# Fused two-layer transformer: unread matrix products in TensorE's waits, the value projection placed earlier, and a looser wait of the low-rank product

## What was changed

A new function issues products whose results nobody reads. They stand at four places: after each of the two transposes of the first layer norm (8 and 5 products, 512 columns each), ahead of the first transpose of the second layer norm (10 of 512 columns), and after the last query projection, ahead of the first row maxima (3 of 256 columns in full float32). The value projection (`project_v`), with its copy by ScalarE (`v_parts`), moves from between the row maxima to ahead of them. The low-rank product no longer waits for the load of Wf; GpSimd's first addition into Wf waits for that load on a semaphore of its own.

```diff
+    def tensor_occupy(count, out_, stationary, moving):
+        for _ in range(count):
+            pe.matmul(out_, stationary, moving, start=True, stop=True)
...
         x1_transpose(0)
+        tensor_occupy(8, PS[:, SB_ + 1, :], oTh[0][:, 0, 0, :], Woh[0][:, 0, :])
         x1_transpose(1)
+        tensor_occupy(5, PS[:, SB_ + 1, :], oTh[0][:, 0, 0, :], Woh[0][:, 0, :])
         attention_done(pe)
...
         def lora_product(k):
             if k == 0:
-                pe.wait_ge(sem("lora"), 48)
+                pe.wait_ge(sem("lora"), 32)
...
         for m in range(FM - DOWN_LAG, FM):
             for i in range(2):
                 tensor_down(m, i)
+        pe.wait_ge(sem("whole_sum"), 2 * FM)
+        tensor_occupy(10, PS[:, KB, :], inth[:, 0, 0:P], Wdh[:, 0, :])
         x2_transpose(0)
...
         for g in range(G):
             project_q(1, g)
+        project_v(0)
+        project_v(1)
+        pe.wait_ge(sem("klo"), 2 * NT)
+        tensor_occupy(3, PS[:, KB, S:2 * S], wq[:, 0, 0:P], x2T[:, 0, :])
         for i in range(AHEAD):
             row_maxima(i)
             if i == UNIT:
                 max_rows(0)
-                project_v(0)
-            if i == UNIT + 1:
-                project_v(1)
             if i == UNIT + 2:
                 spread_norm()
...
             q_parts(1, g)
+        v_parts()
         max_rows(0)
         output_weights_hi()
-        v_parts()
         norm_spread()
...
         def lora_add(k):
             pool.wait_ge(sem("BA_out"), k + 1)
+            if k == 0:
+                pool.wait_ge(sem("lora_W"), 16)
...
-        sync.dma_start(Wf[:], rows_of(a["ffnWT"])).then_inc(sem("lora"), 16)
+        sync.dma_start(Wf[:], rows_of(a["ffnWT"])).then_inc(sem("lora_W"), 16)
```

## The program it belongs to

```python
x = hidden                                              # one core: [256, 512]
x = _layernorm(x + _L0_attn_ref(x, ...))                # latent attention, 32 heads, top-128 mask
x = _layernorm(x + _L0_ffn_ref(x, ...))                 # 4-bit weights, 1376 inner columns
x = _layernorm(x + _L1_attn_ref(x, Wq, Wk, Wv, Wo, bo)) # 32 query heads of 16, 8 key heads
x = _layernorm(x + _L1_ffn_ref(x, W, A, Bm, mag))

def _L0_ffn_ref(x, ...):
    gate, up = x @ Wg, x @ Wu
    return ((gate * sigmoid(gate) * up) @ Wd).astype(float16)

def _L1_attn_ref(x, Wq, Wk, Wv, Wo, bo):
    q, k, v = x @ Wq.T, x @ Wk.T, x @ Wv.T              # split into heads
    att = softmax(q k^T / sqrt(16))
    return (att v) @ Wo.T + bo

def _L1_ffn_ref(x, W, A, Bm, mag):
    eff_W = W + Bm @ A
    column_norm = sqrt(sum(eff_W * eff_W, axis=1))
    return (x @ W.T + (x @ A.T) @ Bm.T) / column_norm * mag
```

## Baseline

| | before |
|---|---|
| time, median of 3 runs | 325.17 us (324.59 to 329.12) |
| the profiled execution's own time | 328.94 us |
| its span on the slowest core (core 3) | 327.6 us |
| spans of the 8 cores | 319.4 to 327.6 us |
| TensorE busy | 270.4 us (83%) |
| VectorE busy | 218.3 us (67%) |
| ScalarE busy | 154.4 us (47%) |
| GpSimd busy | 120.6 us (37%) |
| mean granted TensorE clock, core 3 | 0.928 |

### Its profile

The page is one execution under the profiler, slowest core; times in us unless marked ns, Lnnn a source line. Parts: engine busy times, 40 slices in busy tenths (PEclk is TensorE's granted clock), DMA queues, the critical chain, the costliest instruction groups (busy, mean ns, idle before and its releaser), DMA issues.

```text
span 327.6 us, 4787 instructions; the slowest of 8 cores (319.4 to 327.6 us)
## 1 busy us (share of the span) xinstructions
PE 270.4 (83%) x1588; PEld 203.5 (62%) x1588; DVE 218.3 (67%) x559; ACT 154.4 (47%) x390; POOL 120.6 (37%) x110
## 2 busy tenths in 40 slices
PE   0777997685999899999798859998885969999983
PEld 0675987673868687775575536555654947655462
DVE  0200648899989999999786275876765237953464
ACT  1011343304486575654456325877782313688320
POOL 0000002243464554535412215576764214990001
PEclk9995996979799999999999996999997875999998
DMA  6959998970527683653800006800000495000001
GB/s 164 280 146 309 288 320 256 259 276 1 173 87 204 189 301 83 254 135 126 305 2 0 2 0 189 310 2 0 2 0 0 95 135 64 2 7 0 0 2 64
DMA packets 27428, 41.21 MB, mean 126 GB/s; under 512 B 3621, under 2 KB 14918, under 8 KB 27276
## 3 DMA queue, kind: packets, MB, share of 16 engines
q1 hardware_dynamic: 27404, 40.91, 42.3%
HBM read 37.92 MB, written 0.56 MB: 117 GB/s over the span
## 4 chain that ended last, share of the span: by engine, by line
PE 36%; DVE 34%; ACT 9%; issue 8%; SPq 6%; DMA 4%; POOL 2%; DVEq 0%; ACTq 0%; POOLq 0%
DVE prob L1412 3%; DMA nib_par<-in_nib_par 3%; DVE ints L1261 3%; PE PS L738 3%; DVE gmax L1570 2%; DVE Wol L1267 2%; PE PS L778 2%; PE PS L388 2%; PE PS L451 2%; DVE r L1398 2%; DVE r L1396 2%; DVE r L1400 2%; PE PS L415 2%; ACT prob L1006 2%; DVE acc L1286 2%
## 5 line engine op out<-in xcount | busy, mean ns | idle before, releaser
L1718 POOL TENSOR_TENSOR prob<-prob,rsum 128x512 f32<-128x512 f32 (+1 forms) x16 | 25.5, 1596 | 38.1 <-DVE rsum L1419 37.9
L1006 ACT ACTIVATE prob<-prob,nmax 128x128 f32<-128x128 f32 (+1 forms) x64 | 28.3, 444 | 17.0 <-DVE nmax L1412 17.0
L1709 POOL TENSOR_TENSOR qT<-r 64x512 f32<-64x512 f32 x16 | 20.5, 1279 | 32.9 <-DVE r L1400 32.3
L500 PE MATMUL PS<-kT,qT 128*128 128x128 f32 (+1 forms) x128 | 26.8, 356 | 2.6 <-DVE nmax L1412 2.6
L500 PEld LDWEIGHTS PS<-kT,qT 128*128 128x128 f32 x128 | 20.9, 205 | 11.1 <-issue 9.5
L638 PE MATMUL PS<-x1h,ints 128*128 128x256 f16 x88 | 23.1, 295 | 5.4 <-ACT half L1069 2.3
L1014 ACT ACTIVATE pT<-PS 128x512 f32<-128x512 f32 (+1 forms) x16 | 13.0, 811 | 24.9 <-PE PS L513 24.9
L1570 DVE TENSOR_REDUCE gmax<-PS 128x2 f32<-128x512 f32 x32 | 19.9, 682 | 5.2 <-PE PS L738 5.0
L639 PE MATMUL PS<-x1l,ints 128*128 128x256 f16 x88 | 22.8, 293 | 0.0
L461 PE MATMUL PS<-wt_o,wt_v 128*64 128x512 f32 x64 | 17.0, 607 | 3.7 <-DVE Wol L1267 2.2
L1751 POOL TENSOR_TENSOR Wdl<-wtmp,Wdh 128x512 fp32r<-128x512 f32 x11 | 14.1, 1280 | 15.4 <-ACT Wdh L1058 15.4
(11 more groups left out here) (202 smaller groups left out, 760.3 us busy)
## 6 DMA issues: line engine op xcount, KB each, us to landing
wt_o<-in_o_w SPq DMA_DIRECT2D x8, 1024.0 KB, 7.3
zrep<-zeros SPq DMA_DIRECT2D x11, 384.0 KB, 5.5
ints<-in_qpack SPq DMA_DIRECT2D x11, 384.0 KB, 6.7
wq_i<-in_wq_i SPq DMA_DIRECT2D x4, 1024.0 KB, 11.6
wt_qn<-in_qnT SPq DMA_DIRECT2D x8, 512.0 KB, 5.8
wt_pe<-in_q_pe_w SPq DMA_DIRECT2D x8, 256.0 KB, 6.9
gsc<-in_gsc SPq DMA_DIRECT2D x1, 1408.0 KB, 8.1
wt_k<-in_wkT SPq DMA_DIRECT2D x8, 128.0 KB, 6.3
```

Of the source, the lines that this page charges most:

```text
L500: m = pe.matmul(bank[:, h, 0:nk], qT[c % 3][:, h, j * P:(j + 1) * P], keys, start=True, stop=True)
L1006: ins = act.activation(p, p, ACT.Exp, bias=nmax[i % 3][:, h:h + 1], scale=-1.0, accum_out=psum_[i % 3][:, h:h + 1])
L1709: pool.tensor_tensor(qT[p % 3][KVR:P, 2 * hp:2 * hp + 2, :], r1[u % 2][KVR:P], r2[u % 2][KVR:P], ALU.add).then_inc(sem("q_pe"), 1)
L1718: pool.tensor_tensor(p, p, rsum[i % 3][:].unsqueeze(2).broadcast_to([P, HC, nk]), ALU.mult).then_inc(sem("prob"), 1)
```

## Timing with the edit

Run time went down by 1.2%.

| | before | after |
|---|---|---|
| time, median of 16 runs | 326.68 us | 322.31 us |
| ratio after / before | | 0.9882 (95% interval 0.9854 to 0.9910) |
| the profiled execution's own time | 328.94 us | 323.99 us |
| spans of the 8 cores | 319.4 to 327.6 us | 316.4 to 322.7 us |
| mean granted clock, by core | 0.919 to 0.949 | 0.943 to 0.970 |

A forecast was written before the change was run, and what follows sets the result against it. The prediction took a chain through all engines, with TensorE's part slow at clock 0.50 after each layer norm, as the bound. Its terms 1.3 + 2.2 + 0.3 + 1.6 = 5.4 us gave 319.8 us, between 316.5 and 323.5.

The forecast's parts named there:

- First norm: the opening feed-forward products at the full clock, 1.3 us: After the first layer norm: some twenty feed-forward products on the path take 0.11 us instead of 0.21; 1.3 us kept.
- the expected 2.1 us: After the first layer norm: how much sooner TensorE would be at full clock, before VectorE takes over as the bound.
- the prediction's bound by VectorE: After the first layer norm: VectorE, with about 3.5 us of work per step, becomes the bound, leaving 1.3 us.
- The looser wait of the low-rank product frees nothing: At the low-rank product: dropping its wait for Wf gains nothing, since that load isn't waited for on the core read.
- Second norm: keys and stacking 2.2 us sooner: After the second layer norm: key projection 1.0 us instead of 2.05, transposes also faster; stacking starts about 2.2 us sooner.
- Row maxima: the clock gives 0.3 us at their start: Row maxima: VectorE paces them at 0.64 us each, so the clock gives only about 0.3 us on the first.
- Row maxima: moving the value projection removes 1.6 us of VectorE's idle time: Row maxima: the move removes VectorE's idle pieces of 0.96 and 0.61 us, 1.6 us together.
- The three wide products at no cost: Ahead of the row maxima: with the value projection about 3.2 us, ending about when the stacked tiles land; no cost.
- The rival, that the clock falls all the same: Remaining gaps drop the clock; unread products at 0.45 us overrun their waits by about 1.5 us twice: 328 us; no own chance.

## Afterwards

### Why the prediction held, and which of its terms were mis-sized

The main cause of the gain is the clock. Unread products in the waits of two layer norms keep TensorE's granted clock at 1.00 where it had been 0.50. With those 23 products alone taken out, the stretch from the first norm's transpose to the last low-rank product went from 25.2 back to 26.45 us, and the stretch from the second norm's transpose to the last key projection from 5.2 back to 6.9 us: 2.9 of the 3.6 us that the change gained behind the first norm. Measured were 322.31 us against 326.68 (ratio 0.9882, a gain of 3.9 us), predicted was a gain of 5.4 us, to 319.8 us, within 316.5 to 323.5. The direction and the range held, with the measured time near the range's upper end; several steps did not.

**First norm: the opening feed-forward products at the full clock, 1.3 us.** It measured 1.30 us. TensorE came to the third of the eleven feed-forward steps 2.0 us sooner and to the fourth and all later ones 1.3 us sooner, so only part of the expected 2.1 us arrives. In that third step (4.14 us on core 3) VectorE was busy for 3.45 us, TensorE for 3.25 and ScalarE for 3.05, and TensorE waited for both of the others. That fits the prediction's bound by VectorE, with ScalarE as a part of it.

**The looser wait of the low-rank product frees nothing.** This step failed. It was read from one core of the kernel before, which had nothing to free. On four other cores the same trace shows TensorE waiting for that load, 0.6 to 1.1 us, and once the products ahead run at the full clock, TensorE comes to the wait sooner, while the load doesn't. With the old wait put back into the changed kernel, the stretch went from 25.2 to 26.3 us in the median and to 29.8 us on the worst core, where TensorE waited 2.44 us and then ran at 0.50 for about 6 us. In the median neither half of the change gives the 1.3 us alone: the looser wait without the products left 26.45 us, the products with the old wait 26.3, against 26.5 before. That the prediction's 1.3 us were met was luck in this respect: the sum silently left this wait out.

**Second norm: keys and stacking 2.2 us sooner.** This term was too large. The last key projection came 1.87 us sooner (7.07 to 5.20 us), and the issue of the last stack of keys 1.7 us sooner (10.87 to 9.18 us after the second norm's first transpose). From that issue to the first row maxima the transfers took 6.9 us as before, so the row maxima came 1.7 us sooner; in a second profile of the changed kernel, 1.95. On every core of both kernels the row maxima start 0.1 us after the last keys land, with the DMA engines' busy share at about 1.25, so the transfers set their start, and they kept their length as predicted. Another order of the transfers was not tried.

**Row maxima: the clock gives 0.3 us at their start.** From the first row maxima to the first transpose of them it was 0.29 us.

**Row maxima: moving the value projection removes 1.6 us of VectorE's idle time.** This is the term that was most off: the rest of the row maxima gave 0.5 us. The prediction priced the move as if no slow work were left there. The clock fell to 0.50 between 4.1 and 5.8 us into the row maxima on every core, though TensorE was at work, since VectorE's 0.61 us for each product paces it. The value projection had been what met the low clock; with it gone, the spread of the column norm met it, took 1.91 us instead of 1.05, and left VectorE idle for 1.23 us in place of 0.96 and 0.61. With two more unread products after each pair of row maxima the clock stayed at 1.00, the spread took 1.05 us, the idle piece shrank to 0.39 us, and the stretch went from 12.2 to 11.5 us. The Trainium skill, page "TensorE: Matmul & The Clock Gate", section "A second HAM failure mode: psum-queue depth-cycling", tells of a kernel that cycles through PSUM banks and idles so often in small pieces that the clock swings between its two levels. The trace here agrees in part: three banks in turn, pieces of at most 0.33 us of idle matmul time at a steady pace, and a clock that falls from 1.00 to 0.50 among them, once, without swinging back and forth.

Over the whole kernel the gain of this move is not shown. The later fall also lets the low clock reach further: on one core of the changed kernel, and on five of eight in its second profile, it ran on into the transposed scores and cost 1.2 us there. From the first norm's transpose to the end the changed kernel took 132.2 and 132.8 us in its two profiles, and 132.6 us with the value projection put back and the three wide products left out.

**The three wide products at no cost.** They cost nothing, and they gave nothing that shows: with them the clock falls about 3 us later, but the stretches are the same without them, and the times can't be told apart (ratio 0.9877 against 0.9890, with intervals of 0.9740 to 1.0014 and 0.9815 to 0.9965).

**The rival, that the clock falls all the same.** At the second norm it came true on one core of eight in the profiled run: after ten unread products and gaps of 0.97 and 0.78 us the clock was 0.51, and the stretch to the last key projection took 6.15 us instead of 5.2. That core was the slowest of its run. In the second profile it happened on none, and in all six profiled runs with these products on 3 of 48 cores. The products themselves overran their waits on no core: TensorE still idled 0.4 to 1.0 us behind each of the three groups. So the rival's 328 us, which needed the overrun, did not come.

### What to carry to other kernels

A gain from a faster clock is to be followed to the next wait: here a load that nobody had waited for on the core that was looked at would have taken most of the first norm's part back, so the waits have to be read on all cores and against the new arrival time. Removing one job from a stretch at the low clock hands that clock to the next job in the queue; look at the granted clock of the whole stretch and of the one behind it, and try to fill it where the pace is set by another engine. Unread products paid here only where TensorE's own work on the chain followed: 13 and 10 at two norms gave 1.2 and 1.7 us, 2 after each pair of row maxima gave 0.7 us through the spread of the column norm, and 3 ahead of work paced by another engine gave nothing. A time from the issue of a transfer is to be taken from the first issue of its group: one of three here had been held up in one kernel and not in the other.

### What the runs showed of the hardware

- In the row maxima the granted clock fell from 1.00 to 0.50 while TensorE was issuing a product every 0.61 us, with no idle piece above 0.33 us. With one unread product more for each it stayed at 1.00 on all eight cores.
- With the old wait put back, a wait of 2.44 us in the middle of busy work was followed by about 6 us at the lower clock. It cost 2.2 us beside the wait itself. The clock also fell among the same feed-forward steps on some cores that did not wait, which cost 0.9 us each time; the cause of that stays open.
- The low clock of the row maxima ended about 11 to 12 us after their start on some cores and 16 us after it on others. Where it reached into the transposed scores, these and the rest took 1.2 us longer.
- Stacked transfers issued 1.7 us sooner landed as much sooner: 6.9 us from the first issue of the last stack to its use before and after, with the DMA engines' share at about 1.25 in both.
